# Transposing the expert weights of a fused attention and routed-FFN kernel in the fourth batch and behind attention, instead of two experts a batch

**Profiler page.** The page is one execution under the profiler, slowest core; times in us unless marked ns, Lnnn a source line. Parts: engine busy times, 40 slices in busy tenths (PEclk is TensorE's granted clock), DMA queues, the critical chain, the costliest instruction groups (busy, mean ns, idle before and its releaser), DMA issues.

```text
span 436.1 us, 7304 instructions
## 1 busy us (share of the span) xinstructions
PE 338.6 (78%) x2057; PEld 272.3 (62%) x2057; DVE 212.4 (49%) x1012; ACT 177.7 (41%) x403; POOL 145.4 (33%) x174
## 2 busy tenths in 40 slices
PE   5752999989898979999349999998789949994000
PEld 4341566546565547665239999998789949994000
DVE  3671655468257954764406376111011135763693
ACT  3652164416731661736314725433134404432350
POOL 3000000000000000377724436777777764554021
PEclk9965899999989996999759999999899969998555
DMA  5999101010101001014146546674766785654511
GB/s 154 247 201 189 45 6 50 0 48 2 48 0 48 2 0 48 21 50 151 53 55 203 191 140 220 198 228 160 169 231 221 251 282 186 214 185 140 179 48 48
DMA packets 66517, 53.54 MB, mean 123 GB/s; under 512 B 16328, under 2 KB 53200, under 8 KB 66480
## 3 DMA queue, kind: packets, MB, share of 16 engines
q1 hardware_dynamic: 61936, 43.70, 36.2%
q0 software_dynamic: 4544, 9.38, 6.7%
HBM read 15.95 MB, written 16.66 MB: 75 GB/s over the span
## 4 chain that ended last, share of the span: by engine, by line
PE 40%; DVE 15%; POOL 14%; DMA 11%; issue 7%; ACT 6%; SPq 5%; DVEq 0%; POOLq 0%
POOL sorted_x L488 14%; PE psS L766 11%; PE psO L775 11%; PE psO L750 6%; DMA stage_up<-in_L_ffn_w_up_dram 5%; DMA xin<-sorted_x 4%; SPq L371 3%; DVE QK L942 2%; PE psS L757 2%; PE psW L713 2%; ACT QK L570 2%; PE psW L693 2%; PE psW L721 1%; PE psS L654 1%; PE psS L652 1%
## 5 line engine op out<-in xcount | busy, mean ns | idle before, releaser
L488 POOL DMA_INDIRECT sorted_x<-rec,slots x64 | 61.5, 961 | 196.1 <-DVEq L1031 177.2
L495 POOL DMA_INDIRECT results<-yo,rows x78 | 76.3, 978 | 60.9 <-DVE yo L1061 39.3
L775 PE MATMUL psO<-wdn,probs 128*128 x624 | 85.2, 281 | 1.6 <-ACT probs L587 1.4
L766 PE MATMUL psS<-xe,w_tile 128*128 128x128 f32 x624 | 86.1, 283 | 0.1
L587 ACT ACTIVATE probs<-psS 128x512 f32<-128x512 f32 x78 | 46.6, 597 | 94.2 <-PE psS L766 94.2
L775 PEld LDWEIGHTS psO<-wdn,probs 128*128 128x128 f32 x624 | 78.0, 196 | 3.1 <-issue 3.1
L766 PEld LDWEIGHTS psS<-xe,w_tile 128*128 128x128 f32 x624 | 79.3, 199 | 0.3 <-issue 0.3
L1061 DVE COPY yo<-psO 128x128 f32<-128x128 f32 x78 | 22.7, 291 | 107.8 <-PE psO L775 92.3
L623 ACT ACTIVATE probs<-psS,neg_log_s,r_k 128x1024 f32<-128x1024 f32 x32 | 38.5, 1202 | 63.3 <-PE psS L654 63.3
L750 PE MATMUL psO<-probs,V 128*128 128x512 f32 x128 | 62.2, 611 | 0.0
L757 PE MATMUL psS<-ident,xin 128*128 128x128 f32 x78 | 22.4, 289 | 22.2 <-DMA xin<-sorted_x 22.2
(11 more groups left out here) (192 smaller groups left out, 407.6 us busy)
## 6 DMA issues: line engine op xcount, KB each, us to landing
w_tile<-wup SPq DMA_DIRECT2D x78, 256.0 KB
sorted_x<-no_token SPq DMA_DIRECT2D x2, 2535.0 KB, 24.4
xin<-sorted_x SPq DMA_DIRECT2D x78, 64.0 KB
X<-in_L_attn_x_dram SPq DMA_DIRECT2D x4, 512.0 KB, 4.8
stage_up<-in_L_ffn_w_up_dram SPq DMA_DIRECT2D x8, 256.0 KB, 2.6
stage_dn<-in_L_ffn_w_down_dram SPq DMA_DIRECT2D x8, 256.0 KB, 2.9
QK<-results SPq DMA_DIRECT2D x4, 512.0 KB, 4.6
V<-results SPq DMA_DIRECT2D x4, 512.0 KB, 7.0
```

The lines of the kernel that those rows point to most:

```text
L488: pool.indirect_dma_start(xs[h][:, :], bass.IndirectOffsetOnAxis(ap=slots[:, h, c, t:t + 1], axis=0), rec[:, h * HT + t, :], None).then_in ...
L495: pool.indirect_dma_start(zs_dram[h][:, :], bass.IndirectOffsetOnAxis(ap=rows[:, h, i:i + 1], axis=0), yo[:, t % OUTS, :], None).then_inc( ...
L766: ins = pe.matmul(psU[:, t % 2, part], w_tile[:, t % RING, part], xe[:, t % 2, :], start=True, stop=True)
L775: ins = pe.matmul(psY[:, t % 2, :], hT[:, t % 2, c * P:(c + 1) * P], w, start=(c == 0), stop=(c == IC - 1))
```

**Timings so far.**

| | us |
|---|---|
| median of three runs | 440.59 |
| the profiled execution | 437.8 |
| its span | 436.1 |
| TensorE matmul busy | 338.6 (78%) |
| TensorE weight load busy | 272.3 (62%) |
| VectorE busy | 212.4 (49%) |
| ScalarE busy | 177.7 (41%) |
| GpSimd busy | 145.4 (33%) |

**Task.**

```python
# attention part, on xn = layernorm(x)
q = xn @ Wq.T + bq; k = xn @ Wk.T + bk; v = xn @ Wv.T + bv
scores = layer_norm(q) @ layer_norm(k).T / sqrt(128)      # per batch, 1024 x 1024
out = sigmoid(scores - log(1024)) @ v
x = x + layernorm((out @ Wo.T + bo) * layerscale)
# routed FFN, on xn = layernorm(x): 8 experts, each token uses its best 2
w = softmax(xn @ gate_w.T + expert_bias); keep the top 2, normalised
f = sum over the 2 experts e of w_e * (gelu(xn @ w_up[e].T) @ w_down[e].T)   # 128 -> 512 -> 128
x = x + layernorm(layernorm(f) + xn)
```

**Modification.**

`weights_of` returned a step at j = 0, 1, 5 and 6 of every batch, two experts a batch. It now returns nothing in batches 0 to 2, and in batch 3 one step a score tile: wu and wd of experts 0 to 3. The steps of experts 4 to 7, wu and wd of each in turn, stand behind attention, between the logits of batch 2 and the projection of batch 3. `NJ` is defined earlier, since `weights_of` uses it. SP's program is the same text; its waits follow the new places of the steps, and so does the wait of `copy_weights(0)`. Steps take psW's banks by their number in the list, so the banks of other steps change with it.

```diff
         def weights_of(J):
 
-            b, j = divmod(J, BT)
-            n = {0: 0, 1: 1, 5: 2, 6: 3}.get(j)
-            return [] if n is None else [("wu" if n % 2 == 0 else "wd", 2 * b + n // 2, 0)]
+            n = J - (NJ - BT)
+            return [] if n < 0 else [("wu" if n % 2 == 0 else "wd", n // 2, 0)]
...
+        NJ = B * BT
...
         plan.append(("pv", NJ - 1, None))
         plan += [("step", NJ, s) for s in back(B - 2)[BT - 1]]
+        plan += [("step", NJ, (kind, e, 0)) for e in range(BT // 2, E) for kind in ("wu", "wd")]
 
         plan += [("step", NJ, s) for s in (("pj", B - 1, 0), ("pj", B - 1, 1))]
```

**After the run.** Faster: a run takes 3.2% less time than it did.

The changed kernel takes 426.63 us (median of 4 runs, 425.48 to 427.83) against 441.3 for the kernel before: a ratio of 0.9675, interval 0.9635 to 0.9715. The forecast was 427.1 with a range of 421.5 to 433. Medians are of all runs; ratios leave out the slow ones, more than 1.5% above the fastest of the same kernel (one of e4's six, which was also the profiled one, and two of e10's twelve).

What follows compares the result with a forecast made beforehand. The bound was the path to the expert loop: TensorE until routing, scatters, xin load. Removed steps gain 18.4 us at the scatter, but the late block ends last: loop start 13.5 us earlier, 440.6 - 13.5 = 427.1 us, range 421.5 to 433.

Steps and rivals of the forecast that it cites:

- first wait: First score tile of batch 0: without the wu that waits for stage_up, qkv starts 8.7 us earlier, bounds 7.7 and 9.2.
- sixth tile, batch 2: TensorE already waits 2.29 us for ScalarE's normalisation, so removing the step there gains 0; bound above 0.4.
- seventh tile, batch 2: Removing the wd ahead of pv and rt, behind the logits at low clock, gains 1.3 us, up to VectorE's choice.
- added in batch 3: Eight score tiles now carry wu and wd of experts 0 to 3: 2.4 us added, logits of batch 2 ending at 195.5.
- late block: Experts 4 to 7 behind attention, two load rounds: last eviction at T = 205.0, between 203.7 and 206.7; it ends last.
- copies and xin: SP's four weight copies, then the xin load, serial behind the last eviction: 6.0 us, from 4.8 to 7.0.
- loop start to end, shorter by: From the expert loop's start on, everything shifts rigidly: cost 0, bounds -1.5 and +1.5 us.
- second tiles: Second score tile of batches 0 to 2: removing the wd lets pv start earlier, 3 x 1.66 = 5.0 us.
- Rival 3: VectorE covered the removed steps everywhere; only the first wait goes, 8.7 instead of 18.4 us at routing: 436.8 us, chance 0.07.
- rival 2: TensorE's clock stays low 6 us longer in batch 0 and throughout the late block: 431.8 us, chance 0.16.
- rival 1: Late block hidden, loads landing at once, T under 201, scatter ending last: gain 18.4, 422.2 us, chance 0.07.
- rival 4: Slower: last weight load rounds held up beside the scatter's small packets, one round 18.0 us more: 445.1 us, chance 0.05.

Runs made afterwards that it cites:

- e4: Changed kernel with four staging buffers instead of two and the first three xin loads issued ahead of the four w_tile copies: 425.59 us, ratio 0.9647 to the kernel before.
- e10: Kernel before with dummy identity transposes in TensorE's waits for nT and logits of batches 0 and 1: 437.97 us, ratio 0.992 to the kernel before.
- e12: Kernel before, unedited, run again for a second profile: 440.65 us, ratio 1.0003.
- e11: Changed kernel, unedited, run again beside the kernel before: 426.51 us, ratio 0.967.
- e1: Kernel before with wu and wd of expert 0 moved from the first and second score tile to the third and fourth: 430.97 us, ratio 0.9787.
- e6: Changed kernel with wu and wd of expert 0 back in the sixth tile of batch 2, experts 5 to 7 behind attention: 423.22 us, ratio 0.9589.
- e5: Changed kernel with 41 dummy identity transposes ahead of TensorE's waits for nT and logits of batches 0 and 1: 423.78 us, ratio 0.9594.
- e2: Changed kernel with four staging buffers instead of two: 424.07 us, ratio 0.962 to the kernel before.
- e9: Changed kernel with four staging buffers, expert 0's steps in batch 2's sixth tile, and dummy transposes in the nT and logits waits: 419.61 us, ratio 0.9495.

**Why the prediction was right, and where it was not.**

The median was met within 0.5 us, and what ends last was forecast rightly. That the number came so close is in part luck: terms of the sum were off against each other. The two pairs of profiles against the forecast, in us gained (in the three rows marked "added" us lost):

| step of the prediction | forecast | first pair | second pair (e12, e11) |
|---|---|---|---|
| first wait and second tile, batch 0 | 10.4 | 10.6 | 13.2 |
| sixth and seventh tile, batch 0 | 1.3 | 1.3 | 1.4 |
| first and second tile, batch 1 | 2.1 | 2.0 | 2.0 |
| sixth and seventh tile, batch 1 | 1.2 | 0.9 | 0.9 |
| clock behind the logits of batch 0 | 0 | -1.5 | 0 |
| first and second tile, batch 2 | 2.1 | 2.0 | 2.0 |
| sixth tile, batch 2 | 0 | 0 | 0 |
| seventh tile, batch 2 | 1.3 | 0.2 | 0 |
| at the first scatter | 18.4 | 15.55 | 19.5 |
| added in batch 3 | 2.4 | 2.2 | 2.3 |
| added: late block, to the last eviction | 9.5 | 11.1 | 10.4 |
| added: copies and xin | 6.0 | 5.45 | 5.4 |
| loop start, earlier by | 13.5 | 9.7 | 14.4 |
| loop start to end, shorter by | 0 | 0.3 | 0 |

The measured columns are the shift of the same instruction between the two traces, from one place to the next. In the first pair: pv of the second tile by 10.60 (51.61 to 41.01), the second nT step of batch 0 by 14.87 (116.74 to 101.87), the first one of batch 1 by 15.38 (161.28 to 145.90), the scatter by 15.55.

**The first wait.** Its cause, its place and that nothing replaces it were right (e1). Its size was taken from one execution in which stage_up landed at 41.72. The wait was 7.68 us there, 10.62 in e12 and 11.22 in e10, so in the second pair qkv starts 10.9 us earlier (45.05 to 34.14), not 8.7. This is the term that the profile of one execution could not give.

**The other steps of batches 0 to 2.** The second tiles, each worth 1.6 us because a wd waits for VectorE and pv waits behind it, were right, and the sixth tile of batch 2 at 0 was right (e6). Rival 3, that VectorE covered all of them, is refuted by the same rows.

**The clock was the step that failed.** I wrote that the removed wd of the seventh tile of batch 2 brings 1.3 us, up to what VectorE allows, and kept the clock elsewhere as it was. The wd had run inside a stretch of half clock (0.50 from 162 to 172 us). In the changed kernel there is such a stretch again (148 to 158). The windows of the kernel before and of the changed kernel:

```profile
162.00:172.00 10.00, 8.22 (x31) 6.84 (x32) 3.17 (x12) 3.32 (x6) 0.00 (x0) 0.50 0.04 12
...
148.00:158.00 10.00, 8.57 (x25) 6.18 (x25) 4.36 (x16) 1.35 (x3) 0.00 (x0) 0.50 0.01 2
```

With the wd gone pv and the scores run inside it: 5.76 us (152.90 to 158.66), where they took 4.09 before (170.12 to 174.21). That gives back 1.67 of the 1.85 us for which the wd had held TensorE. rt came at 158.66, 1.2 us behind the choice, which on VectorE was ready at 157.4. The term was 0.2 us in the first pair and nothing in the second. In the first profile the stretch behind the logits of batch 0 lost 1.5 us as well; in the second pair nothing is lost there (17.5 us ahead of it and behind it). My rival 2 named the half clock behind the waits for nT, but put its price on the start of batch 0, where the clock in fact rose by 37, and on the late block. e5 and e10 settle that it is the clock: with TensorE given work in these waits the way from nT to rt is shorter in both kernels, and in e10, at full clock from 160 to 175, rt waits for VectorE. Why the clock falls in one execution and not in another at the same waits, the runs leave open.

**The late block** ended last, as forecast (the loop starts 49.5 and 48.8 us behind the first scatter, not 43.7, and e2 and e6 shorten that by shortening the block; rival 1 is refuted). It was 1.6 us longer than forecast (0.9 in e11): in the first profile the last two loads of stage_up landed in 3.0 and 3.8 us beside the scatter and those of stage_dn in 3.2 and 4.0, instead of the 2.6 and 2.9 that I took from quiet stretches, and the clock was 0.50 in 200 to 202. That is rival 4's mechanism at a small fraction of its price; slower was never near.

**Copies and xin** took 5.45 us from the last eviction to the first transpose, inside my 4.8 to 7.0. By the rule of the Trainium skill that I set beside it ("DMA: Bandwidth & Descriptors", Queues, rings and completion order) I had worked out 7.0. xin landed 2.1 us after its issue, some 5.1 us after the copies' first issue. By the 5.2 us that I took for the copies, it came in together with their end and not 1.85 behind it. The trace of the changed kernel does not show the landing of the copies themselves, so the order is neither shown nor contradicted; only my adding of a whole landing time to it was wrong.

So the close median is a first wait worth more than I took against the clock. In the second pair the scatter comes 19.5 us earlier for 18.4 forecast, 2.8 more by the first wait and the second tile and 1.7 less by the rest, and 5.1 us are given back from there to the loop for 4.9 forecast. Each pair alone would have told another story: 10.0 us in one, 14.4 in the other.

**What to carry to other kernels.**

A step that waits for a DMA in an in-order queue costs its wait wherever it is on the chain, and moving it two places down may give most of what a larger rearrangement gives (here 10.0 of 14.7 us). When work is moved into slack, count the serial tail behind it, here the second load round, the copies and the read that queues behind them, and not only the engine's time: the slack of 11.8 us turned into the new end of the chain. Put steps into waits that TensorE has anyway, as e6 and e9 do, before putting them at the end: in e6 they cost nothing. And price a step that runs at half clock with care: when it is removed, the work behind it can move into the same stretch and give the gain back (here 1.67 of 1.85 us). Profile a kernel twice before trusting a wait for a DMA to a microsecond.

**What the runs showed of the hardware that I had not expected.**

- Waits of 0.91 and 1.42 us, with one short step between them, were followed by a fall of TensorE to the half clock (0.50 in 104 to 107 us; 16 logits passes in 3.56 us). In another execution of the same kernel the same waits left it at the full clock there (1.92 us, then 0.50 from 106 on). In the order of the kernel before, where the first of these waits was 0.51, these logits took 1.92 or 1.93 in all three profiles (before, e1, e12).
- Transposes of the identity in those waits brought the logits of batches 0 and 1 to 1.85 and 2.25 us (e5), though half clock still followed them in batch 1. In the order of the kernel before they kept the clock at 1.00 from 160 to 175 us, and the median fell by 3.3 us (e10).
- The landing of the first 256 KB load behind the 5 MB clear ranged from 20.9 to 24.9 us over the traces of this case, and carried into the kernel before: landed 2.3 us later (e12), its first scatter started 2.2 us later.
- The 256 KB loads of stage_up landed in 2.6 us in the median in the kernel before, and the last two in 3.0 and 3.8 us beside GpSimd's indirect DMAs in the changed kernel (stage_dn: 2.9, then 3.2 and 4.0).
